# Eight transformer layers on one core: GpSimd's split of the MLP weights is placed around its normalisation, and VectorE takes the last maxima, the values and the operand split in another order

### What does this kernel compute?

```python
for l in range(8):                                   # 8 sequences of 256 rows, D = 192, 12 heads of 16
    xn = layernorm(out) * ln1_g[l] + ln1_b[l]
    q, k, v = (einsum('bshd,hed->bshe', heads(xn), w[l]) + b[l] for w, b in (q, k, v))
    attn = softmax(einsum('bshe,bthe->bhst', q, k) / sqrt(16))
    out = out + einsum('bhst,bthd->bshd', attn, v).reshape(B, S, D)
    h = layernorm(out) * ln2_g[l] + ln2_b[l]
    h = gelu(h @ w1[l].T + b1[l])                    # 192 -> 768
    out = out + (h @ w2[l].T + b2[l])                # 768 -> 192
```

### What does the change do?

GpSimd rounds both halves of the weight before its second root instead of one, and subtracts after waiting until VectorE has written the normed MLP input (`xhat2_ready`). VectorE splits the MLP operand before the first maxima of a turn instead of after them, and ends a turn with the last maxima, the values, the negation and the MLP's output instead of output, maxima, negation and values.

```diff
@@ GpSimd, body(i, c, l)
                 if l is not None:
-                    split_w1(l, (0,))
+                    split_w1(l, (0, 1))
                 if mlp and back2:
                     norm(1, pool2_step, i - 2, tok)
                 if l is not None:
-                    split_w1(l, (1, 2, 3))
+                    pool.wait_ge(xhat2_ready, i - 1)
+                    split_w1(l, (2, 3))
@@ VectorE, unit(i, c, ...)
+                if back3:
+                    mlp_split(i - 3)
                 if now:
                     maxima(i, 0)
-                if back3:
-                    mlp_split(i - 3)
                 if nxt:
                     low_parts(i + 1, (0, 1))
...
                     maxima(i, 4)
                 if back2:
                     output_normed(i - 2)
+                if now:
+                    maxima(i, 5)
+                if nxt:
+                    values(i + 1, (c + 1) % COPIES)
+                if now:
+                    negated(i, 1)
                 if back3:
                     mlp_out(i - 3)
-                if now:
-                    maxima(i, 5)
-                    negated(i, 1)
-                if nxt:
-                    values(i + 1, (c + 1) % COPIES)
```

### What did one profiled run look like?

The page is one execution under the profiler, slowest core; times in us unless marked ns, Lnnn a source line. Parts: engine busy times, 40 slices in busy tenths (PEclk is TensorE's granted clock), DMA queues, the critical chain, the costliest instruction groups (busy, mean ns, idle before and its releaser), DMA issues. The chain is left out here.

```text
span 2990.6 us, 60112 instructions
## 1 busy us (share of the span) xinstructions
PE 2377.3 (79%) x17688; PEld 1863.6 (62%) x17688; DVE 1688.1 (56%) x4528; ACT 1492.5 (50%) x3068; POOL 576.1 (19%) x2121
## 2 busy tenths in 40 slices
PE   1677725998998989989899998957459837759998
PEld 1455523676776767767676676744349724539998
DVE  2455455777777777777777777732235454443222
ACT  0233303776776767767677776734114304333432
POOL 2011112223233233332333223210000010000000
PEclk9698865999999999999999999979659957779999
DMA  5322014554545445454454554400124233312000
GB/s 91 81 55 55 2 27 96 103 90 91 109 88 110 89 91 113 87 108 89 91 116 86 105 98 92 71 12 16 33 78 146 97 65 72 66 29 80 0 0 22
DMA packets 257347, 220.24 MB, mean 74 GB/s; under 512 B 75184, under 2 KB 248240, under 8 KB 257200
## 3 DMA queue, kind: packets, MB, share of 16 engines
q1 hardware_dynamic: 251440, 217.07, 34.7%
q0 software_dynamic: 768, 1.57, 0.5%
q10 hardware_dynamic: 4992, 0.02, 0.1%
HBM read 150.53 MB, written 68.03 MB: 73 GB/s over the span
## 5 line engine op out<-in xcount | busy, mean ns | idle before, releaser
L1015 DVE TENSOR_REDUCE vit_mx<-vit_ps 128x4 f32<-128x1024 f32 x384 | 468.3, 1220 | 56.2 <-PE vit_ps L538 54.2
L814 ACT ACTIVATE vit_pt<-vit_ps 128x512 f32<-128x512 f32 x768 | 416.8, 594 | 95.0 <-PE vit_ps L561 92.2
L653 PE MATMUL vit_ps<-vit_w,vit_hid 128*128 128x192 f32 x1536 | 293.5, 335 | 0.6 <-ACT vit_hid L842 0.6
L653 PEld LDWEIGHTS vit_ps<-vit_w,vit_hid 128*128 128x128 f32 x1536 | 244.7, 190 | 22.5 <-issue 12.5
L538 PE MATMUL vit_ps<-vit_ks,vit_qs 48*128 48x256 f32 x1536 | 199.4, 339 | 49.5 <-DVE vit_mx L1015 27.7
L81 POOL TENSOR_TENSOR vit_rt<-vit_rt 128x2 f32<-128x2 f32 x384 | 74.4, 194 | 833.8 <-DVE vit_rt L955 813.8
L842 ACT ACTIVATE vit_hid<-vit_ps,vit_b 128x256 f32<-128x256 f32 x384 | 181.9, 475 | 97.1 <-PE vit_ps L641 77.1
L579 PE MATMUL vit_ps<-vit_pt,vit_va 128*32 128x256 f32 x3072 | 214.9, 398 | 9.1 <-DVE vit_va L997 8.6
L538 PEld LDWEIGHTS vit_ps<-vit_ks,vit_qs 48*128 48x128 f32 x1536 | 118.8, 191 | 153.2 <-issue 82.1
L561 PE MATMUL vit_ps<-vit_qs,vit_ks 64*128 64x256 f32 x1536 | 181.5, 302 | 1.4 <-ACT vit_pt L814 1.4
L2027 ACT ACTIVATE ex_hid<-ex_ps,ex_b 128x256 f32<-128x256 f32 x192 | 91.2, 475 | 151.4 <-PE ex_ps L1973 151.4
(11 more groups left out here) (389 smaller groups left out, 5592.5 us busy)
## 6 DMA issues: line engine op xcount, KB each, us to landing
query_key_parts<-vit_cq SPq DMA_DIRECT2D x128, 384.0 KB, 3.1
vit_qs<-query_key_parts SPq DMA_DIRECT2D x384, 96.0 KB, 3.3
vit_ks<-query_key_parts SPq DMA_DIRECT2D x384, 96.0 KB, 4.4
moe_w<-in_moe_w_dram SPq DMA_DIRECT2D x16, 768.0 KB, 4.4
moe_w<-in_moe_w_dram SPq DMA_DIRECT2D x16, 576.0 KB, 4.9
query_key_parts<-tok_cq SPq DMA_DIRECT2D x16, 384.0 KB, 3.0
query_key_parts<-l_cq SPq DMA_DIRECT2D x16, 384.0 KB, 3.0
tok_qs<-query_key_parts SPq DMA_DIRECT2D x48, 96.0 KB, 3.0
```

The costliest lines, as they stand in the source:

```text
L653: last = mm(ps[:, 5, t * D:(t + 1) * D], hid[:, m, t * P:(t + 1) * P], w2[:, m, :], start=(m == 0), stop=(m == FC - 1))
L814: go(pt[:, hd, :, :].rearrange("p t s -> p (t s)"), ps[:, 3 + a, :], ACT.Exp, scale=SCALE).then_inc(p_ready, 1)
L1015: v.tensor_reduce(mx[:, p // HALF, p % HALF, :], ps[:, 0:2, :].rearrange("p a (t s) -> p (a t) s", t=T), AX.X, ALU.max).then_inc(mx_done, 1)
```

### How long did it take before?

| what | us |
|---|---|
| time, median of 3 runs (2993.97 to 3004.00) | 3002.27 |
| the profiled execution: its own time, and its span | 2992.66, 2990.6 |
| TensorE matmul, weight load busy | 2377.3 (79%), 1863.6 (62%) |
| VectorE, ScalarE, GpSimd busy | 1688.1 (56%), 1492.5 (50%), 576.1 (19%) |
| TensorE idle ahead of the scores (L538) | 49.5, of it 27.7 for VectorE's maxima (L1015) |
| TensorE idle ahead of the first MLP product (L637) | 16.4, of it 15.9 for VectorE's operand split (L1097) |
| TensorE idle ahead of the weighted values (L579) | 9.1, of it 8.6 for VectorE's values (L997) |

### What was expected?

A chain through all engines was taken to set the pace of an ordinary turn. Split turns (28 us) and the seam of every turn (24 us) sum to 52 of 3002 us: 2950 us predicted, between 2928 and 2978.

### Did it help?

New time over old: 0.9939, so faster.

The changed kernel takes 2982.80 us in the median of six runs (2971.41 to 2987.54), beside 3001.76 us for the kernel before (2990.97 to 3004.00). The ratio is 0.9939, with a 95% interval from 0.9914 to 0.9964: about 18 us gained, where 52 were forecast, and 2982.80 lies above the forecast range of 2928 to 2978 us. The profiled executions have spans of 2985.6 and 2990.6 us.

A forecast was written before the change was run, and what follows sets the result against it.

The forecast's parts named there:

- That saves some 4 us: Weight-split turn: scalings passing before GpSimd's subtractions save some 4 us, taken as 4 net, times seven: 28 us.
- the forecast allowed 1.8: Weight-split turn: VectorE's negation and operand split, meeting GpSimd's subtractions, may wait one part, 1.8 us.
- The end of every turn: Seam of each turn: MLP's output leaves the path ahead of the last maxima; 0.4 us in some 60 turns, 24 us.
- the wait for the operand split would go: Seam of each turn: TensorE's wait for the operand split, 15.9 us in the costliest groups, goes.
- The other side: First maxima hold second scores, held negation costs split turns their gain; 0.3 us more in 60 turns, 3020 us; slower 0.04.

### Why was the prediction wrong?

**The main cause: of the two gains that were expected one came for the most part, and the other was nil, because a second limit stood right behind the first.** The change had to free VectorE's scalings of the normed MLP input from GpSimd's weight split, in one turn of each of seven layers, and the forecast booked 4 us for each, 28 us in all. The scalings were freed (0.34 us each after up to 1.96), and the gain was nil: with GpSimd's new order alone the kernel took 0.9995 of the time before (0.9978 to 1.0012). The keys of the next unit came hardly sooner, since in just that turn the DMA queue waits for the old layer's end and loads biases and normalisation weights of the new one, ahead of writing the key parts. TensorE's stall of 4.7 us for the scaled input became one of 4.1 to 5.3 us for the keys in the changed kernel. With the parts written before those loads, and nothing else altered, the changed kernel went to 0.9827 of the time before, from 0.9939. The same move in the kernel before gave 0.9993. So neither repair gave anything alone, and together they gave about what was forecast for the first: beside VectorE's new order alone (0.9935), both together give 0.9935 - 0.9827 = 0.0108 of the time before, 32 us. The parts written early with VectorE's new order but GpSimd's old one, and the two repairs without VectorE's new order, were not run, so it isn't shown whether the 32 us need VectorE's order too.

**The step that failed** is "That saves some 4 us", taken seven times as 28 us. It took the time by which VectorE's scalings were held up for the time that TensorE would gain, on a path (roots, normed input, last maxima, next scores) on which the transfer of the keys doesn't stand. The trace of the kernel before held the warning: directly behind the stall of 4.71 us, TensorE waited again, 0.78 us, for the keys. So in that turn the keys and not the scaled input set the start of the scores, and an earlier scaled input could only lengthen the wait for them. In five of the seven split turns the maxima came last instead, and there the room was small too: with GpSimd's new order alone the split turn became shorter by 0.36 us in the mean (28.24 to 27.88), 2.5 us in all and not 28.

**The path of that turn was otherwise read rightly.** The forecast let the subtractions, in their new place, hold VectorE's negation and operand split, and they did (0.34 and 1.12 us instead of 0.17 and 0.42, so some 0.9 us together, where the forecast allowed 1.8). But in the turn looked at TensorE was waiting for the keys until 1089.72, when VectorE was through with the split at 1089.30, so that cost nothing there.

**The end of every turn, where VectorE's new order was to save 0.4 us, was forecast at 24 us and gave about 19** (VectorE's new order alone: 0.9935, interval 0.9915 to 0.9955, so 13 to 25 us; in the traces the layers alone gave 14, and an ordinary turn 0.3 us). The last maxima ahead of the MLP's output took TensorE's wait for them from 27.7 to 3.2 us, and the earlier values took the wait for the values away (8.6 us), as forecast. The forecast that the wait for the operand split would go was wrong: it is 19.0 us, after 15.9. The wait for the low parts of the next queries and keys, which the forecast left out, went from 10.8 to 22.5 us. So some 33 us of waiting went and 15 came, and that the sum came near is in part luck. In its new place, right behind the MLP's output, the operand split runs while GpSimd adds that same output to the stream, and its second step takes 1.06 us in the mean instead of 0.43. These two rows of the timelines after, GpSimd's and VectorE's, stand in one ordinary turn:

```profile
1204.62 1.11 POOL L414 TENSOR_TENSOR x_stream<-x_stream,vit_yb 128x384 f32<-128x384 f32 x1 [4.01 <-DVE vit_yb L1107]
...
1204.91 1.11 DVE L1096 TENSOR_TENSOR vit_xl<-vit_xn,vit_xs 128x256 fp32r<-128x256 f32 x1
```

With the addition held back until the split was done, the step took 0.43 us again and an ordinary turn 21.50 instead of 21.71 us; TensorE's wait for the split fell to 4.8 us, but its wait for the low parts rose to 36.3, and by the time of the whole kernel (0.9912, interval 0.9884 to 0.9941, beside 0.9939 with an interval of 0.9914 to 0.9964) that gain can't be told from zero.

**A turn that was left out:** in the seventh of the eight turns of a layer (`b == 6`), too, weight loads stand in the DMA queue, there ahead of the key reads. It was held by the keys in both kernels (waits of 1.4 to 1.8 us before, 1.6 to 2.0 after), and was no shorter after the change: 24.14 us after 23.55. Two other kernels with VectorE's old order took 23.70 (with GpSimd's new order alone) and 23.82 (with the parts written early), so a part of the difference is spread between traces; the gain of the ordinary turns does not show there. Loads moved in that turn were not tried.

**The other side** that was named had two halves. The first maxima, now behind the operand split, did not hold the second scores: the scores wait 3.2 us in all for maxima. The negation held by the subtractions did not cost the split turns their gain either; the keys did.

### What carries over to other kernels?

Before a stall is booked as a gain, look at the wait that stands directly behind it, and ask of every other input of the next instruction when it would have come had the stall not been: the gain ends at the second-latest. Where a periodic extra (here the weights of a new layer) falls into one turn, look at all queues in that turn: here the layer change delayed VectorE (by GpSimd's split) and the keys (by the weight loads) in the same turn, and only the two repairs together paid. And when an operation is moved, ask what its output releases on another engine, and whether that then runs beside the operation that has come to stand behind it.

### What did the runs show of the hardware?

VectorE and GpSimd held each other up, but not with every operation. In the kernel before, while GpSimd's weight parts ran, a VectorE scaling from SBUF (the engines' working memory) into SBUF took up to 1.96 us instead of 0.34; each of the first three ended as one part ended, so one scaling passed for each part. The first two of the four scalings, and the first of the three parts beside them:

```profile
1084.05 1.40 DVE L1058 TENSOR_SCALAR vit_xh<-x_stream,vit_mv,vit_rt 128x128 f32 x1 [2.32 <-POOL vit_rt L87]
1085.36 1.96 DVE L1059 TENSOR_SCALAR vit_xh<-x_stream,vit_mv,vit_rt 128x128 f32 x1
```

```profile
1083.89 1.47 POOL L433 TENSOR_TENSOR vit_w1h<-vit_w,vit_one 128x768 fp32r<-128x768 f32 x1
```

The step of the operand split that subtracts one SBUF tile from another took 1.06 us in the mean instead of 0.43 where it runs beside GpSimd's addition. The maxima, which VectorE reduces from PSUM (the memory that TensorE writes its products to), took 1.22 us beside GpSimd's subtraction as elsewhere, and the values (one input from PSUM) 0.61, after 0.62 without it. The Trainium skill, on its page "SBUF — State Buffer", section "Who interferes with whom", says that GpSimd's SBUF ports are the second pair of VectorE's: a VectorE operation contends for it in a two-port mode, where whichever engine comes first holds the pair for the whole instruction, or with two inputs in SBUF, and not with at most one SBUF input outside those modes. The trace agrees in all four cases, though no row here shows in which mode the scaling ran.

TensorE's clock had its share in the split turn. This is the busy time by stretches of the changed kernel: the work up to the stall, the stall for the keys, the work behind it. The stretch's length comes first, then the busy time of TensorE's products, its weight loads, VectorE, ScalarE and GpSimd, then TensorE's granted clock (1.00 is full speed), the DMA share and GB/s.

```profile
1076.00:1084.00 8.00, 7.58 (x80) 5.24 (x78) 5.56 (x17) 6.21 (x13) 4.61 (x15) 1.00 0.79 173
1084.00:1089.70 5.70, 0.38 (x4) 0.14 (x2) 5.01 (x10) 1.02 (x2) 4.43 (x3) 0.90 1.04 136
1089.70:1095.00 5.30, 5.28 (x30) 3.23 (x30) 1.23 (x1) 2.13 (x4) 0.00 (x0) 0.50 0.18 70
```

And of the one with the parts written first, behind its wait of 1.15 us:

```profile
1077.20:1081.00 3.80, 3.76 (x26) 1.95 (x27) 3.51 (x7) 2.15 (x5) 2.98 (x3) 0.57 0.28 110
```

The clock fell to its lower level (0.50 of full speed, 1.2 GHz of 2.4) in the stretch of 5.7 us in which TensorE worked for 0.38, and stayed there for the 5.3 us of work behind it. Behind the short wait it fell too, but not for as long: 0.57 in the mean of 3.8 us.
